# Two DMA transposes for each head's probabilities, and a batch's bound placed behind the key projection

### What is the reference?

```python
q = jnp.einsum('qdh,bcd->bhcq', Q, x) * sq
k = jnp.einsum('qdh,bcd->bhcq', K, x) * sq
v = jnp.einsum('vdh,bcd->bhcv', V, x) * sv
att = jnp.einsum('bhcq,bhCq->bhcC', q, k) / d_query
att = jnp.where(causal, att, -jnp.inf)
p = jax.nn.softmax(att, axis=-1)
y = jnp.einsum('bhcC,bhCv->bhcv', p, v)
z = jnp.einsum('dvh,bhcv->bcd', W, y) * (math.sqrt(d_embed / d_value) / num_heads)
x = layernorm(x + z)
# then 8 experts of 128 -> 256 -> 128 with relu, weighted by the top 2 gates, and
x = layernorm(x + ffn(x))
```

### Which lines change?

Each head's transpose is issued as two DMAs, each with half of the columns: the high part (`part` 0) once the three semaphores of the high part have come, the low part (`part` 1) once `lo_23` has. Both raise the same semaphore, so that the waits on `pt_in` ask for 32 instead of 16 for each pair. In the three steps with a bound, its product stands behind the key projection on TensorE, and its eviction behind the key's on VectorE, which now also comes behind the third piece's maxima.

```diff
     def slot_uses(s):
-        return (q_uses(s) + y_uses(s) + z_uses(s) + b_uses(s) + k_uses(s)
+        return (q_uses(s) + y_uses(s) + z_uses(s) + k_uses(s) + b_uses(s)
                 + AFTER_K.get(s, []) + late_uses(s))
...
-                def turn(n, h):
+                def turn_part(n, h, part):
                     if n == 0:
                         sp.wait_ge(m_filled, filled_at(("K", 1)))
-                    sp.wait_ge(lo_23, 2 * n + h + 1)
+                    if part == 0:
+                        sp.wait_ge(hi_01, n + 1)
+                        sp.wait_ge(hi_2, n + 1)
+                        sp.wait_ge(hi_3, 2 * n + h + 1)
+                    else:
+                        sp.wait_ge(lo_23, 2 * n + h + 1)
                     if n >= 2:
                         sp.wait_ge(pv_filled, 2 * n - 3 + h)
                     sp.dma_start_transpose(
-                        p_t[:, n % 2, h, :].rearrange("k (m q) -> k m q", q=P),
-                        ph[:, n % 2, h, :, :].rearrange("p a c -> p (a c)")).then_inc(pt_in[n % 2][h], 16)
+                        p_t[:, n % 2, h, part * COLS:(part + 1) * COLS].rearrange("k (m q) -> k m q", q=P),
+                        ph[:, n % 2, h, part, :]).then_inc(pt_in[n % 2][h], 16)
+
+                def turn(n, h):
+                    turn_part(n, h, 0)
+                    turn_part(n, h, 1)
...
-                        pool.wait_ge(pt_in[n % 2][h], 16 * (n // 2))
+                        pool.wait_ge(pt_in[n % 2][h], 32 * (n // 2))
...
-                            act.wait_ge(pt_in[n % 2][h], 16 * (n // 2))
+                            act.wait_ge(pt_in[n % 2][h], 32 * (n // 2))
...
-                    for use in b_uses(s):
-                        low(use)
                     if s >= 3:
                         maxima(s, 2)
-                    for use in k_uses(s):
+                    for use in k_uses(s) + b_uses(s):
                         low(use)
...
-                    pe.wait_ge(pt_in[n % 2][h], 16 * (n // 2 + 1))
+                    pe.wait_ge(pt_in[n % 2][h], 32 * (n // 2 + 1))
...
-                    for use in b_uses(s) + k_uses(s):
+                    for use in k_uses(s) + b_uses(s):
                         give(use)
```

### Where does the old version spend its time?

One profiled execution on the slowest core, in us unless ns is written; L12 is line 12 of the kernel. 1 busy time (PEld: TensorE's weight loads), 2 busy tenths in 40 slices (PEclk: granted clock), 3 DMA queues, 4 the chain that ended last, 5 costly groups with the idle time before them and its releaser, 6 DMA issues.

```text
span 402.8 us, 11549 instructions
## 1 busy us (share of the span) xinstructions
PE 389.5 (97%) x4318; PEld 301.2 (75%) x4318; DVE 327.0 (81%) x751; ACT 288.4 (72%) x557; POOL 305.9 (76%) x298
## 2 busy tenths in 40 slices
PE   7899999999999999999999999999899999999992
PEld 6666777777777777777777777777688888888882
DVE  2798898888789898788989788988839768788774
ACT  2598888888888788897888889898854444444440
POOL 2278768877776879997689998889896528778684
PEclk9999999999999999999999999999999999999997
DMA  8829977899988999998798886898997222333430
GB/s 183 236 40 173 182 134 132 156 166 144 175 149 132 149 165 159 151 170 133 134 173 163 166 156 133 154 183 174 194 186 188 80 81 82 87 118 86 118 93 26
DMA packets 178710, 57.43 MB, mean 143 GB/s; under 512 B 167040, under 2 KB 174208, under 8 KB 178464
## 3 DMA queue, kind: packets, MB, share of 16 engines
q1 hardware_dynamic: 178512, 56.12, 73.2%
q10 hardware_dynamic: 144, 0.59, 0.6%
HBM read 13.64 MB, written 1.11 MB: 37 GB/s over the span
## 4 chain that ended last, share of the span: by engine, by line
PE 83%; ACT 6%; DVE 3%; issue 3%; POOL 2%; DMA 2%; SPq 0%; DVEq 0%; POOLq 0%; ACTq 0%
PE ps_m L362 21%; PE ps_s L1164 17%; PE ps_s L362 15%; PE ps_z L362 5%; PE ps_y L1194 5%; PE ps_y L1196 4%; PE ps_y L1195 4%; PE ps_m L1204 4%; ACT p L687 3%; PE ps_s L1172 3%; DMA k_raw<-in_L_attn_K_dram 2%; DVE top_raw L887 2%; ACT ph L702 1%; ACT v L676 1%; POOL ph L509 0%
## 5 line engine op out<-in xcount | busy, mean ns | idle before, releaser
L509 POOL TENSOR_TENSOR ph<-p,ph 128x896 f16<-128x896 f32 x64 | 121.5, 1898 | 21.8 <-ACT ph L702 16.6
L687 ACT ACTIVATE p<-ps_s,top 128x128 f32<-128x128 f32 (+3 forms) x256 | 117.3, 531 | 13.9 <-DVE top L892 13.7
L887 DVE TENSOR_REDUCE top_raw<-ps_s 128x2 f32<-128x256 f32 (+3 forms) x128 | 102.1, 818 | 27.3 <-PE ps_s L1172 27.1
L1164 PE MATMUL ps_s<-kt,qt 64*128 64x128 f32 (+3 forms) x768 | 86.8, 345 | 0.7 <-ACT p L687 0.7
L790 ACT ACTIVATE qt<-ps_s 128x512 fp32r<-128x512 f32 x64 | 38.3, 598 | 52.1 <-PE ps_s L362 52.0
L1164 PEld LDWEIGHTS ps_s<-kt,qt 64*128 64x128 f32 x768 | 54.7, 185 | 27.3 <-issue 11.7
L1194 PEld LDWEIGHTS ps_y<-v,p_t 128*128 128x128 f16 x640 | 57.3, 97 | 10.3 <-issue 7.4
L1194 PE MATMUL ps_y<-v,p_t 128*128 128x66 f16 x640 | 64.7, 195 | 0.0
L1195 PE MATMUL ps_y<-v,p_t 128*128 128x64 f16 x640 | 64.1, 192 | 0.0
L1196 PE MATMUL ps_y<-v,p_t 128*128 128x66 f16 x640 | 64.0, 193 | 0.0
L1020 DVE SCALAR_TENSOR_TENSOR kt<-ps_s,qt 128x512 fp32r<-128x512 f32 x64 | 43.9, 686 | 17.9 <-ACT qt L790 16.3
(11 more groups left out here) (181 smaller groups left out, 759.5 us busy)
## 6 DMA issues: line engine op xcount, KB each, us to landing
c_row<-c_rows SPq DMA_DIRECT2D x32, 256.0 KB, 3.3
x<-in_L_attn_x_dram SPq DMA_DIRECT2D x4, 256.0 KB, 6.1
p_t<-ph SPq DMA_TRANSPOSE x64, 5.5
w_first<-in_L_ffn_W_dram SPq DMA_DIRECT2D x6, 128.0 KB, 4.2
out_dram<-x SPq DMA_DIRECT2D x3, 256.0 KB, 2.5
q_raw<-in_L_attn_Q_dram ACTq DMA_DIRECT2D x1, 512.0 KB, 5.6
k_raw<-in_L_attn_K_dram SPq DMA_DIRECT2D x1, 512.0 KB, 7.5
v_raw<-in_L_attn_V_dram SPq DMA_DIRECT2D x1, 512.0 KB, 5.1
```

Source lines behind the costliest of these rows:

```text
L509: pool.tensor_tensor(ph[:, n % 2, h, 1, cols], p[:, n % 2, h, cols], ph[:, n % 2, h, 0, cols], ALU.subtract).then_inc(lo_23, 1)
L687: nc.scalar.activation(p[:, n % 2, h, Q_AT[q]:Q_AT[q] + w], ps_s[:, (3 * n + k) % 2, h, S_AT[q]:S_AT[q] + w], ACT.Exp, bias=top[:, n % 2, ...
L887: nc.vector.tensor_reduce(top_raw[:, n % 2, q, :, 0], ps_s[:, (3 * n + k) % 2, :, S_AT[q]:S_AT[q] + w], AX.X, ALU.max, negate=True).then_i ...
L1164: nc.tensor.matmul(banks[h][:, S_AT[q]:S_AT[q] + w], qt[rows[h], n % 2, a, q * P:w], kt[rows[h], n % 2, c, 0:w], start=i == 0 and q == PIE ...
```

### How fast was the old version?

| what | value |
|---|---|
| median of 3 runs | 404.61 us (404.61 to 404.71) |
| the profiled execution | 404.62 us, span 402.8 us |
| granted TensorE clock, mean | 0.994 |
| TensorE busy | 389.5 us (97%), 4318 matmuls |
| VectorE, ScalarE, GpSimd busy | 327.0, 288.4, 305.9 us |
| DMA queue q1 | 178512 packets, 56.12 MB, 73.2% of 16 engines |
| `p_t<-ph` transposes | 64, landing 5.5 us after issue (median) |

### What did the forecast say?

The prediction took TensorE's own work to set the pace in the attention stage. About zero from the transposes and 0.1 us from the bound's move made 404.6 - 0.1, about 404.5 us, range 403.5 to 408.5 us.

### Did it help?

New time over old: 1.0235, so slower.

The changed kernel takes 414.15 us (median of 6 runs, 411.51 to 416.20) against 404.62 us before in the same runs (404.50 to 404.80): slower by 2.35%, ratio 1.0235 with a 95% interval of 1.0204 to 1.0266. The profiled execution took 414.81 us with a span of 413.0 us, 10.2 us more than before.

A forecast was written before the change was run, and what follows sets the result against it.

The forecast's parts named there:

- The bound's move is rare: three times: Three steps' bound product moved behind the key projection: key's low part released earlier on VectorE, a gain of 0.1 us.
- The transposes: On SyncE's queue: earlier landing gains TensorE about zero; four halves fit 8.45 us per pair if each takes under 2.11 us.
- A fixed cost in each issue: Part f of each 3.1 us issue on SyncE's queue; halves fit up to f = 1.1 us, assumed below that.
- The strongest way to the other side: On SyncE's queue, f of 1.55 us makes four halves 9.3 us; some 30 pairs lose 0.85 us, ending near 430 us.

### Why was the prediction wrong?

The forecast was 404.5 us, no change; measured were 414.15 us. The main cause is a step that the forecast priced at nearly nothing: the move of the bound of v behind the key projection, and of its eviction behind other work on VectorE. With that move alone, and one transpose for each head as before, the kernel took 412.80 us against 404.61.

- **The step that failed: "The bound's move is rare: three times", worth a gain of 0.1 us in all.** The forecast looked at what stood ahead of the bound's product on TensorE and asked who gains from the move; it didn't ask who waits for the bound. In the same step the value product of the pair's second head waits for the bound's eviction, since both lie in one bank. Before, at the second bound, VectorE began that eviction at 133.11 us, and the value product began at 133.40: 0.29 us later, the same distance as behind the stalls after, so nothing was to spare. The change puts the maxima of the scores' third piece (1.22 + 0.16 us) and the key's low part (0.68 us) ahead of the eviction, and TensorE stood idle for 2.3 us in each of the three steps, 6.9 us in all. The gain was mis-sized too, on the other side: the forecast let the product of 0.35 us stay, and behind the key projection TensorE is done with the scores 0.39 us sooner in each of these steps, but the stall swallows that. With the transposes alone the kernel took 404.84 us; with the whole change but VectorE's old order it took 404.42 us. So the cause is shown: the eviction's new place on VectorE, not the transposes and not the product's place on TensorE.

- **The clock, which the forecast left out.** Behind two of the three stalls the granted clock fell from 1.00 to 0.50 (2.4 to 1.2 GHz) for some 3 us. With the stalls filled by ten dummy transposes each, the clock stayed at 1.00 and the kernel took 410.42 us. The Trainium skill, in "TensorE: Matmul & The Clock Gate", section "The HAM clock gate", says that the engine's clock is gated down by default and released by its activity; the trace agrees, with 0.50 behind two stalls and 1.00 where work filled them. Behind the third stall, of the same 2.29 us, the clock held at 1.00, and no run shows what decides it.

- **The sum, as the trace has it.** Three stalls cost 1.95, 1.92 and 1.90 us net, 5.8 us in all (read from the kernel with filled stalls, whose clock held: 2.3 us later in the step behind each bound, less the 0.39 us gained on TensorE ahead of it). The two drops behind the stalls took about 1.5 and 1.4 us (12.31 and 12.32 us for steps that take 10.80 and 10.90 at the full clock). A drop at 17 us, ahead of everything that the change touches, took 1.6 us in this execution. Together that is 10.3 us, against 10.36 us by which the last step of the loop starts later and 10.2 us of span. The spread of the runs, 411.51 to 416.20 us, fits a number of drops that differs from run to run; only the traced ones are shown.

- **The transposes: right.** The forecast said that nothing on TensorE waits for them, and that four half issues fit the 8.45 us from one pair of heads to the next. That held but for a trifle: before, weight loads waited for a transpose three times, 0.8 us in all, and with the transposes alone the loop ended 0.14 us sooner. A half took 1.42 us of issue against 3.10 us for the whole head, 5.7 us for the four, and landed 3.6 us after its issue against 5.5. The pair's step stayed at 8.45 us. A fixed cost in each issue, which the forecast feared, doesn't show: two halves take 2.84 us, less than one whole. What hardly shrinks, by these medians, is the time from the end of an issue to the landing: 5.5 - 3.1 = 2.4 us before and 3.6 - 1.4 = 2.2 us after. The Trainium skill says of DMAs issued from GpSimd, in "DMA: Bandwidth & Descriptors", section "Anatomy of one DMA", that their fixed cost lies mostly in the completion rather than in the setup; these DMAs are issued from SyncE, and the rows fit that, as what stays when the columns are halved lies behind the issue. What the 2.2 us consist of isn't shown.

- **The strongest way to the other side: right direction, wrong cause.** It put the danger of a slower kernel into the issue queue, with 430 us. With the transposes alone the kernel took 404.84 us; the loss came from the three rare steps with a bound instead.

### What carries over to other kernels?

When a diff moves one instruction in the order of an engine, first list who waits for its result, and read in the trace how much earlier that result now comes than its reader needs it; here the margin was 0.35 us at one bound and nothing at the other two, and 2 us of work were put ahead of it. Moving the product on TensorE and leaving VectorE's order alone cost nothing (404.42 us against 404.61). In this kernel a result that lies in the same bank as another product is waited for even where its value isn't needed there. A stall on TensorE can cost more than its length, as two of the three here did by 1.4 to 1.5 us each: price the clock's drop behind it, and if the stall can't be removed, filling it with harmless work gives that part back (here 414.15 to 410.42 us).

### What was not expected of the hardware?

- An idle stretch of 2.3 us on TensorE, after more than 20 us of work without a gap, was followed by the half clock for some 3 us in some cases and not in others: two of three in the changed kernel's trace, one of three with the bound's move alone. With the stalls filled, to at most 0.7 us of idleness, the clock held behind all three.
- A drop of the clock at 17 us, behind an idle stretch of about 1.2 us that all six traced kernels have, came in two of them, the whole change and the one with VectorE's old order; TensorE's instructions up to there are those of before. What decides whether it comes is open.
- Two DMA transposes of half the columns took less time on the issuing queue (2 x 1.42 us) than one of the whole (3.10 us).
